# Expert layer in groups of 125 rows with the rows as the loaded operand and the second products one group behind

**Profile.** One profiled execution on the slowest core, in us unless ns is written; L12 is line 12 of the kernel. 1 busy time (PEld: TensorE's weight loads), 2 busy tenths in 40 slices (PEclk: granted clock), 3 DMA queues, 4 the chain that ended last, 5 costly groups with the idle time before them and its releaser, 6 DMA issues. The chain is left out here.

```text
span 4816.2 us, 53013 instructions
## 1 busy us (share of the span) xinstructions
PE 3416.2 (71%) x15494; PEld 2440.3 (51%) x15494; DVE 2850.0 (59%) x4872; ACT 1359.5 (28%) x2236; POOL 1328.0 (28%) x1371
## 2 busy tenths in 40 slices
PE   1417767722499999999998986689234978745883
PEld 1206656411377777777766743349222522345772
DVE  4039976666866675777789846537555157413552
ACT  1002200234222223766667821112021100113330
POOL 4746557100064531322244400000000057011101
PEclk8659967655799999999999998899665999957986
DMA  2027734200044544555545521101101057117663
GB/s 76 3 69 197 180 84 125 73 0 0 24 142 156 163 137 119 168 153 151 156 142 159 164 96 73 44 11 42 38 3 55 11 150 195 23 43 209 222 219 111
DMA packets 224033, 504.13 MB, mean 105 GB/s; under 512 B 58565, under 2 KB 72453, under 8 KB 222430
## 3 DMA queue, kind: packets, MB, share of 16 engines
q0 software_dynamic: 105936, 250.80, 19.4%
q1 hardware_dynamic: 117870, 250.46, 15.5%
HBM read 407.79 MB, written 93.12 MB: 104 GB/s over the span
## 5 line engine op out<-in xcount | busy, mean ns | idle before, releaser
L2123 PE MATMUL l_ps<-l_w_high,l_left_high 128*125 128x512 f32 x1600 | 658.6, 412 | 42.9 <-DVE l_left_low L2091 42.9
L2123 PE MATMUL l_ps<-l_w_low,l_left_high 128*125 128x512 f32 x1600 | 656.8, 411 | 0.0
L2123 PE MATMUL l_ps<-l_w_high,l_left_low 128*125 128x512 f32 x1600 | 655.4, 410 | 0.0
L2279 POOL DMA_INDIRECT l1s_g<-Y,by_dst x336 | 320.7, 954 | 585.6 <-DVE l1s_g_low L2335 517.6
L2123 PEld LDWEIGHTS l_ps<-l_w_high,l_left_high 128*125 128x125 f32 x1600 | 299.5, 187 | 127.9 <-issue 53.5
L2123 PEld LDWEIGHTS l_ps<-l_w_high,l_left_low 128*125 128x125 f32 x1600 | 299.4, 187 | 76.3 <-issue 0.8
L2123 PEld LDWEIGHTS l_ps<-l_w_low,l_left_high 128*125 128x125 f32 x1600 | 299.4, 187 | 73.7 <-issue 0.6
L2091 DVE TENSOR_TENSOR l_left_low<-l_XT,l_left_high 128x1000 fp32r<-128x1000 f32 x200 | 239.5, 1198 | 129.7 <-ACT l_left_high L2087 115.5
L2239 DVE TENSOR_SCALAR pairs_starts<-pairs_nodes,by_dst 128x250 bf16<-128x250 f16 x840 | 225.3, 302 | 138.3 <-PE pairs_ps L2215 133.0
L2083 ACT ACTIVATE l_out<-l_ps 125x512 f32<-125x512 f32 x180 | 107.2, 596 | 608.3 <-PE l_ps L2123 526.4
L2349 DVE TENSOR_TENSOR X<-X,l1s_ps 125x512 f32 x336 | 229.6, 683 | 75.6 <-PE l1s_ps L2318 47.6
(11 more groups left out here) (676 smaller groups left out, 7647.5 us busy)
## 6 DMA issues: line engine op xcount, KB each, us to landing
f_w<-in_L_ffn_w_dram SPq DMA_DIRECT2D x24, 2048.0 KB, 8.2
Y<-l_out SPq DMA_DIRECT2D x160, 250.0 KB
l_w<-in_L_gnn_weight_dram SPq DMA_DIRECT2D x128, 256.0 KB, 5.7
pairs_ends<-hot_table POOLq DMA_DIRECT2D x105, 250.0 KB, 4.8
f_results<-f_y SPq DMA_DIRECT2D x24, 500.0 KB
X<-in_x_dram SPq DMA_DIRECT2D x2, 5000.0 KB
l_gate_rows_in<-l_kept SPq DMA_DIRECT2D x10, 1000.0 KB
pair_count<-pairs_counts POOLq DMA_DIRECT2D x5, 1220.7 KB
```

What stands on the lines that cost most here:

```text
L2123: last = pe.matmul(ps[u][:, :], a, b, start=m == 0, stop=m == len(todo) - 1)
L2279: pool.indirect_dma_start(g[:, s % GR, :], None, Y[v], bass.IndirectOffsetOnAxis(ap=K.by_dst[:, j, YROW:YROW + 1], axis=0)).then_inc(gathe ...
```

**Old kernel.**

| | value |
|---|---|
| median of 3 runs | 4822.25 us (4816.63 to 4828.69) |
| profiled execution, its own time | 4818.03 us |
| span in the profile | 4816.2 us |
| mean granted TensorE clock | 0.845 of full |
| TensorE busy | 3416.2 us (71%) |
| VectorE busy | 2850.0 us (59%) |
| ScalarE busy | 1359.5 us (28%) |
| GpSimd busy | 1328.0 us (28%) |

**Reference program.**

```python
def _L3_ffn_ref(hidden_states, w1, b1, w2, b2, wr, br):
    E, H, I = (8, 1024, 512)
    x = hidden_states.reshape(-1, h)          # 1250 x 1024
    logits = x @ wr + br
    probs = jax.nn.softmax(logits, axis=-1)
    top_p, top_i = jax.lax.top_k(probs, 2)
    gate = top_p[:, 0] / (top_p[:, 0] + top_p[:, 1])
    top1 = top_i[:, 0]
    out = jnp.zeros_like(x)
    for e in range(n_experts):
        hmid = jax.nn.gelu(x @ w1[e] + b1[e], approximate=False)
        hout = hmid @ w2[e] + b2[e]
        mask = top1 == e
        out = out + jnp.where(mask[:, None], hout * gate[:, None], 0.0)
    return out.reshape(b, s, h)
...
x = x + _L3_ffn_ref(_layernorm(x, axis=-1)[None], L3_ffn_w1, ...)[0]
```

**Change tried.** A group has 125 rows, and there are seventeen. For the first products the 125 rows are now the operand that is loaded, and 512 columns of w1 are streamed; the result has rows on its partitions, so ScalarE copies it out of the accumulator, TensorE turns it, and the Gelu reads the turned values. The second products of a group are issued after the first products of the next group. Weights are loaded, split and waited for in halves, the biases have semaphores of their own, row buffers are three deep and gathered with the index taken in place. The hidden parts have two buffers. The loops over groups are written out. Lines taken away are shown only where they say something the new ones do not.

```diff
@@ -2839,9 +2839,9 @@
 
 
     NE, F, FC = 8, 512, 4
-    ROWS = 2 * R
-    GROUPS = -(-((N + NE * (ROWS - 1)) // ROWS) // 2) * 2
-    S = 2 * GROUPS
+    ROWS = R
+    GROUPS = (N + NE * (ROWS - 1)) // ROWS
+    S = GROUPS
     with ExitStack() as st:
         sb = lambda n, s, d=F32: st.enter_context(nc.sbuf_tensor(f"f3_{n}", s, d))
         normed = K.scratch("f3_normed", [N, D])
@@ -3025,195 +3025,241 @@
 def experts(nc, K, I, S, normed, ids, expert, results):
...
     F, FC = 512, 4
-    QUADS = 4
...
     with ExitStack() as st:
         sb = lambda n, s, d=F32: st.enter_context(nc.sbuf_tensor(f"f3_{n}", s, d))
         sem = lambda n: semaphore(nc, st, f"f3_{n}")
+        ROWS_KEPT = 3
         w1, w2 = sb("w1", [128, KC, F]), sb("w2", [128, FC, D])
         w1_high, w1_low = sb("w1_high", [128, KC, F], F32R), sb("w1_low", [128, KC, F], F32R)
         w2_high, w2_low = sb("w2_high", [128, FC, D], F32R), sb("w2_low", [128, FC, D], F32R)
         b1, b2 = sb("b1", [128, 2, FC]), sb("b2", [R, 2, D])
-        index, rows = sb("index", [R, QUADS, 1], I32), sb("rows", [R, QUADS, D])
-        x_high, x_low = sb("x_high", [128, KC, 2 * R], F32R), sb("x_low", [128, KC, 2 * R], F32R)
-        hT = sb("hT", [128, FC, 2 * R])
-        h_high, h_low = sb("h_high", [128, FC, 2 * R], F32R), sb("h_low", [128, FC, 2 * R], F32R)
+        rows = sb("rows", [R, ROWS_KEPT, D])
+        x_high, x_low = sb("x_high", [128, KC, R], F32R), sb("x_low", [128, KC, R], F32R)
+        h_rows, hT = sb("h_rows", [R, F]), sb("hT", [128, FC, R])
+        h_high, h_low = sb("h_high", [128, 2, FC, R], F32R), sb("h_low", [128, 2, FC, R], F32R)
         y = sb("y", [R, 2, D])
         turn = st.enter_context(nc.psum_tensor("f3_turn", [128, 2, 512], F32))
-        upper = st.enter_context(nc.psum_tensor("f3_up", [128, 2, 512], F32))
-        lower = [st.enter_context(nc.psum_tensor(f"f3_down{u}", [R, D], F32)) for u in range(2)]
+        upper = st.enter_context(nc.psum_tensor("f3_up", [R, F], F32))
+        h_turn = st.enter_context(nc.psum_tensor("f3_h_turn", [128, 512], F32))
+        lower = st.enter_context(nc.psum_tensor("f3_down", [R, D], F32))
         w1_in, w2_in = lanes(nc, st, "f3_w1_in"), lanes(nc, st, "f3_w2_in")
...
+        bias_in, turned = lanes(nc, st, "f3_bias_in"), sem("turned")
+        fetched = lanes(nc, st, "f3_fetched", ROWS_KEPT, pool_dma=True)
+        x_top, x_full, up_done, h_taken, h_turned, h_top, h_full = (
+            sem(n) for n in ("x_top", "x_full", "up_done", "h_taken", "h_turned", "h_top", "h_full"))
         w1_top, w2_top, w1_split, w2_split = (sem(n) for n in ("w1_top", "w2_top", "w1_split", "w2_split"))
...
+        down_done, consumed = sem("down_done"), sem("consumed")
+        stored = lanes(nc, st, "f3_stored")
+        halves_of = lambda w, q: slice(q * (w.shape[1] // 2), (q + 1) * (w.shape[1] // 2))
         with nc.Block() as block:
             @block.gpsimd
             def _(pool):
...
+                for g in range(S):
+                    if g >= ROWS_KEPT:
+                        pool.wait_ge(turned, g - ROWS_KEPT + 1)
+                    pool.indirect_dma_start(rows[:, g % ROWS_KEPT, :], None, normed,
+                                            bass.IndirectOffsetOnAxis(ap=ids[:, g:g + 1], axis=0)
+                                            ).then_inc(fetched[g % ROWS_KEPT], 16)
             @block.sync
             def _(sp):
...
+                def load_w1(g, e):
+                    chunks = I["L3_ffn_w1"][ds(e, 1)].rearrange("a (c p) n -> p (a c) n", p=128)
+                    for q in range(2):
+                        part = halves_of(w1, q)
+                        if g:
+                            sp.wait_ge(w1_split, 2 * (g - 1) + q + 1)
+                        sp.dma_start(w1[:, part, :], chunks[:, part, :]).then_inc(w1_in[q], 16)
+                def load_w2(g, e):
+                    chunks = I["L3_ffn_w2"][ds(e, 1)].rearrange("a (c p) n -> p (a c) n", p=128)
+                    for q in range(2):
+                        part = halves_of(w2, q)
+                        if g:
+                            sp.wait_ge(w2_split, 2 * (g - 1) + q + 1)
+                        sp.dma_start(w2[:, part, :], chunks[:, part, :]).then_inc(w2_in[q], 16)
                     with nc.allow_non_contiguous_dma(reason="a column of biases per chunk"):
...
-                        sp.dma_start(w1[:, :, :], one(I["L3_ffn_w1"]).rearrange("a (c p) n -> p (a c) n", p=128)).then_inc(w1_in[v], 16)
...
+                        sp.dma_start(b1[:, g % 2, :], I["L3_ffn_b1"][ds(e, 1)].rearrange("a (c p) -> p (a c)", p=128)).then_inc(bias_in[g % 2], 16)
+                    sp.dma_start(b2[:, g % 2, :], I["L3_ffn_b2"][ds(e, 1)].broadcast_to([R, D])).then_inc(bias_in[g % 2], 16)
+                def store(g):
+                    sp.wait_ge(consumed, g + 1)
+                    sp.dma_start(results[g * R:(g + 1) * R, :], y[:, g % 2, :]).then_inc(stored[g % 2], 16)
+                of = lambda g: sp.value_load(expert[0:1, g:g + 1], min_val=0, max_val=7)
+                e = of(0)
+                load_w1(0, e)
+                load_w2(0, e)
+                e = of(1)
+                load_w1(1, e)
+                for g in range(S):
+                    if g + 1 < S:
+                        after = of(g + 2) if g + 2 < S else None
+                        if after is not None:
+                            load_w1(g + 2, after)
+                        if g:
+                            store(g - 1)
+                        load_w2(g + 1, e)
+                        e = after
+                    else:
+                        store(g - 1)
+                store(S - 1)
+                for u in range(2):
+                    sp.wait_ge(stored[u], 16 * ((S + 1 - u) // 2))
             @block.tensor
             def _(pe):
...
-                    for m in range(FC):
...
-                            pe, upper[:, m // 2, (m % 2) * 256:(m % 2) * 256 + 2 * R],
-                            [(w1_high[:, k, 128 * m:128 * (m + 1)], w1_low[:, k, 128 * m:128 * (m + 1)]) for k in range(KC)],
-                            [(x_high[:, k, :], x_low[:, k, :]) for k in range(KC)])
...
+                def turn_x(g):
+                    pe.wait_ge(fetched[g % ROWS_KEPT], 16 * (g // ROWS_KEPT + 1))
+                    if g:
+                        pe.wait_ge(x_full, g)
+                    for k in range(KC):
+                        last = pe.transpose(turn[:, k // 4, (k % 4) * R:(k % 4 + 1) * R],
+                                            rows[:, g % ROWS_KEPT, 128 * k:128 * (k + 1)], K.ident[0:R, 0:R])
+                    last.then_inc(turned, 1)
+                def up(g):
+                    pe.wait_ge(x_full, g + 1)
+                    if g:
+                        pe.wait_ge(h_taken, g)
+                    for k in range(KC):
+                        if k % 4 == 0:
+                            pe.wait_ge(w1_split, 2 * g + k // 4 + 1)
+                        last = products_of_halves(pe, upper[:, :], [(x_high[:, k, :], x_low[:, k, :])],
+                                                  [(w1_high[:, k, :], w1_low[:, k, :])], start=k == 0, stop=k == KC - 1)
+                        if k % 4 == 3:
                             last.then_inc(up_done, 1)
...
+                def turn_h(g):
+                    pe.wait_ge(h_taken, g + 1)
+                    if g:
+                        pe.wait_ge(h_top, g)
+                    for k in range(FC):
+                        last = pe.transpose(h_turn[:, k * R:(k + 1) * R], h_rows[:, 128 * k:128 * (k + 1)], K.ident[0:R, 0:R])
+                    last.then_inc(h_turned, 1)
+                def down(g):
+                    u = g % 2
+                    pe.wait_ge(h_full, g + 1)
+                    if g:
+                        pe.wait_ge(consumed, g)
+                    for k in range(FC):
+                        if k % 2 == 0:
+                            pe.wait_ge(w2_split, 2 * g + k // 2 + 1)
                         for b in range(2):
                             cols = slice(512 * b, 512 * (b + 1))
...
+                            last = products_of_halves(pe, lower[:, cols], [(h_high[:, u, k, :], h_low[:, u, k, :])],
+                                                      [(w2_high[:, k, cols], w2_low[:, k, cols])], start=k == 0, stop=k == FC - 1)
+                        if k % 2 == 1:
+                            last.then_inc(down_done, 1)
+                turn_x(0)
+                for g in range(S):
+                    up(g)
+                    if g + 1 < S:
+                        turn_x(g + 1)
+                    turn_h(g)
+                    if g:
+                        down(g - 1)
+                down(S - 1)
             @block.scalar
             def _(act):
...
+                def top_w1(g, q):
+                    part = halves_of(w1, q)
+                    act.wait_ge(w1_in[q], 16 * (g + 1))
+                    if g:
```

(160 more changed lines are left out.)

**Effect.** Run time went up by 0.62%.

The changed kernel takes 4853.99 us (4848.79 to 4861.37, 4 runs) and the kernel before 4825.47 us in the same comparison: a ratio of 1.0062, 95% interval 1.0042 to 1.0083. It is slower by about 29 us. The forecast was 4748 us.

What follows compares the result with a forecast made beforehand. Transfers were taken to bound the expert stage: 16 us start + 17 groups x 17.8 us + 8 us tail = 327 us, 74 us less than 401, giving 4748 us, range 4710 to 4787 us.

Steps and rivals of the forecast that it cites:

- TensorE stops being the limit: Expert stage: TensorE needs 14 us a group, 238 us for 17; VectorE and ScalarE about 12.3 and 11 us; transfers become tight.
- the waits of TensorE inside a group vanish: Expert stage: waits on transposed rows and the hidden layer leave the path, filled by second products of the group before.
- The size of a group: Expert stage, each 125-row group: at least 16.6 us of transfers plus 1.2 us of gaps, 17.8 us.
- volume: Transfers of a group: of 7.0 MB a period before, one gather and one store of 0.5 MB go, 6.0 MB stay.
- The rate: Transfer queues in the expert stage: full at 361 GB/s, so a group cannot be shorter than 16.6 us.
- the gaps: Transfers of each group: single weight buffers add 1.2 us, from 16.6 to 17.8 us.
- The start: Beginning of the expert stage: shrinks to some 16 us, as the first products need half a weight.
- The stage before: Expert stage of the kernel before: some 401 us, from first weight load to last sum, with groups of 30.55 us.
- the forecast gain of 74 us: Whole expert stage: 327 us after the change, 74 us less than 401.
- The way to a slower kernel that was named: Expert stage: TensorE waits for transfers, clock stays at half, 28 us a group, stage 500 us, total 4921 us; slower 0.04.

**Why the prediction was wrong.**

**The main cause.** In every group but the first the changed kernel waits for one transfer that is far slower than its size: the copy of the second bias, one row of 4 KB repeated over 125 partitions. In 16 of 17 groups the Gelu starts 0.07 us after the last write with which the bias transfers report themselves done. From the issue of the second bias to the Gelu it is 13.7 us, and from there to the next such issue 9.3 us (medians), so a group takes 22.8 us. Seventeen of these are 388 us, where twelve groups of 30.55 us were 367 us. With that copy made to 128 partitions and nothing else altered the bias took 9.5 us instead of 13.7, and the kernel 4778.15 us, 0.9916 (0.9897 to 0.9936) of the kernel before, where the change as made has 1.0062 (1.0042 to 1.0083). That is about 70 us for three more rows. With the stores of 125 result rows cut into 112 and 13 as well, it took 4760.97 us, a ratio of 0.9879 (0.9862 to 0.9895).

The Trainium skill, page "DMA: Bandwidth & Descriptors", section "Why a DMA increments its semaphore by 16 and not by 1", states that a copy runs on the largest number of DMA engines up to 16 that divides the slowest dimension of both its ends, which would be 5 for 125 rows, 16 for 128 and 112, and 13 for 13. The traces agree: a 125-row copy has one write to its semaphore 0.5 us after the issue and five when it lands, a 128-row copy sixteen, and the stores of 112 and 13 rows together 30, which is 16, 13 and one early write. These are counts of reports; which engine moved which bytes no trace here tells.

**That TensorE stops being the limit: right.** The change was forecast to cut its work to 14 us a group, and to keep VectorE and ScalarE under that. From 4410 to 4690 us TensorE is busy 172.74 of 280 us, or 14 us for each 22.8 us group, VectorE 11.2 us and ScalarE 9.6 us.

**That the waits of TensorE inside a group vanish: wrong.** The prediction let the second products of the group before fill them. The order of work does that, but a new wait came in: ScalarE stands 13.6 us a group before the Gelu, and TensorE then waits for ScalarE, 106.9 us in 11 groups. The prediction had read which transfer carried how many bytes, and not which instruction each transfer holds up. The biases are issued behind the next w2, which waits for a split that stands behind the Gelu.

**The size of a group: the step that failed.** It was put at 16.6 us for 6.0 MB at 361 GB/s and 1.2 us of gaps, 17.8 us in all. It measured 22.8 us, since a group lasts as long as the loop of bias and Gelu and not as long as its bytes. In the terms of that sum, volume was not underestimated: 239 GB/s x 22.8 us is 5.4 MB. The rate and the gaps were missed. 361 GB/s was read in two microseconds in which weights came in over 128 partitions, and it was used for a mix that holds copies of 125 rows. The DMA share of 0.81 leaves, by an estimate, 4.3 us of a group idle instead of 1.2, and in the other 18.5 us 5.4 MB go at 295 GB/s. With the bias on 128 partitions, at nearly the same DMA share (0.80 against 0.81), the rate over 280 us rose from 239 to 278 GB/s and a group took 18.8 us; the same estimate gives 347 GB/s and 3.8 us idle. So the wide copy brought the rate near the forecast one, and the gaps stayed too short. With the stores cut as well a group took 18.3 us. That is near the 17.8 us forecast in part by luck, as 281 GB/s x 18.3 us is 5.1 MB and not 6.0. Of the error of the stage, 16 x (22.8 - 17.8) = 80 us lie here.

**The start: also too short.** By the sum, the first result would have come 42 us after the first weight load (16 us, one group of 17.8 us, a tail of 8 us). It came after 4405.89 - 4341.38 = 64.5 us, 22 us late. Before, it came after 4404.53 - 4343.22 = 61.3 us, so the start did not shrink at all. The first result sum before, and the first turning of gathered rows after:

```profile
4404.53 1.22 DVE L3212 TENSOR_TENSOR f_y<-f_down,f_b 125x1024 f32<-125x1024 f32 x1
```

```profile
4361.90 1.93 PE L3119 MATMUL f_turn<-ident,f_rows 125*128 125x125 f32 x8 [53.82 <-DMA f_rows<-f_normed,f_ids]
```

The first products needed half a weight, but also gathered rows, and TensorE could turn these only at 4361.90 us, 20.5 us after the first load. The second group then waited another 9.3 us before its Gelu. 80 + 22 = 102 us is the error of the stage, 429.4 us where 327 were forecast. The stage before was put at 401 us and is 395.2 us, so 6 us of the forecast gain of 74 us were not there to gain.

**The way to a slower kernel that was named: its condition came true, its price did not.** It was a TensorE that waits for transfers in every group and so runs at half its clock, with groups of 28 us. The waits came. The granted clock fell from 0.91 to 0.79 in the same 280 us and not to half. With only the second bias's copy altered the granted clock is 0.84, and 70 us are gone. In these runs the slow clock followed the waits.

**What the alternatives are worth.** With the biases issued ahead of w2 the kernel took 4836.94 us, ratio 1.0043 (1.0026 to 1.0060): the way from the Gelu to the next second bias fell from 9.3 to 4.7 us, but that bias took 17.8 us to reach the Gelu instead of 13.7, and the landing of the weights rose from 14.1 to 17.7 us. Without the first bias of 4-byte pieces it took 4836.57 us beside 4815.78 us, in one execution. The kernel before, with its second bias on 128 partitions, stayed at 0.9992 (0.9981 to 1.0003): TensorE set its pace, 30.55 us a group, and hid the slow copy. The change took 8 us off that for each group of half the rows, which makes 17 slow copies where there were 12, in a loop that waits for each.

**What stays open.** With the second bias and the stores widened, ScalarE still waits about 8.6 us before each Gelu, and still for the bias: the Gelu starts 0.07 us after its last write. A group takes 18.3 us, where no engine is busy for more than 13.3 us of it. Moving the biases ahead of w2 was tried with the 125-row copy only, so what that order is worth with the wide one is not known. With the biases ahead of w2, half of the weights left out and the 125-row copy kept, a group took 18.3 us too, in one execution, and the bias still took 13.8 us to reach the Gelu, so volume by itself does not explain the rest. The gathers of 125 rows were left as they are in every run.

**What to carry to other kernels.**

When a change moves the limit from an engine to the transfers, count for each transfer what waits for it and where its issue stands in the program order, not only its bytes; the 361 GB/s read from wide copies did not hold for the mix here. Give a copy that others wait for 128 partitions even if a few rows are wasted, or cut it at a multiple of 16 rows: here 125 to 128 was worth 70 us, and 125 to 112 and 13 was worth 18 us. A copy that costs nothing in the kernel before (0.9992 when mended) can be the whole loss of the kernel after (1.0062 to 0.9916).

**What was not expected of the hardware.**

- A copy of 500 KB over 125 partitions costs the transfers around it more than one of 512 KB over 128: weights of 1 MB landed after 14.1 us beside the first and 10.0 us beside the second, and the copy itself let the Gelu start after 13.7 and 9.5 us. The first reports with six writes, the second with sixteen.
- A full DMA share is not a full rate. Over 2 us, a share of 1.04 came with 385 GB/s in the kernel with the wide bias and with 239 GB/s in the kernel after, where 1.03 had come with 344 GB/s just before. The window of the first, and the two of the second:

```profile
4416.00:4418.00 2.00, 0.00 (x0) 0.00 (x0) 0.00 (x0) 0.00 (x0) 0.00 (x0) 0.64 1.04 385
```

```profile
4416.00:4418.00 2.00, 2.00 (x10) 1.61 (x9) 1.16 (x1) 0.00 (x0) 0.00 (x0) 1.00 1.03 344
...
4420.00:4422.00 2.00, 2.00 (x10) 1.62 (x9) 0.00 (x0) 0.00 (x0) 0.00 (x0) 1.00 1.04 239
```

- Moving a transfer ahead in a loaded queue moved the delay to those behind it: the wait for the biases fell by 4.4 us a group (13.6 to 9.2), and the landing of the weights rose by 3.6 us (14.1 to 17.7).
